# Query norms by products with a column of ones, and the low part of the hidden ahead of the block transposes

## The diff under test

The four transposes of the squares, followed by a sum over 128 columns on VectorE, become four fp32 products with a column of ones: the squares of 128 tokens are the stationary operand, the ones (128x1) the moving one, and each product leaves one column of sums in bank 2. VectorE adds the epsilon straight from bank 2. In the expert stage the low part of the hidden is made ahead of the block transposes and no longer behind them.

```diff
@@ vector, expert stage
                         hidden(m, n2, h)
+                        hidden_low(n2, h)
                         for u in units_at(n2 - BLOCK_LAG):
                             key_blocks(u)
-                        hidden_low(n2, h)
@@ vector, head stage
             def query_squares(N):
-                v.wait_ge(q_sq_turned, N + 1)
-                V.tensor_reduce(qst[:], bank[2][:].rearrange("p (i d) -> p i d", d=HD), AX.X, ALU.add).then_inc(q_summed, 1)
                 v.wait_ge(q_summed, N + 1)
-                V.tensor_scalar(qss[:], qst[:], HD * EPS, None, ALU.add).then_inc(q_sum_eps, 1)
+                V.tensor_scalar(qss[:], bank[2][:, 0:HTILES], HD * EPS, None, ALU.add).then_inc(q_sum_eps, 1)
@@ tensor, head stage
                 pe.wait_ge(q_sq, N + 1)
                 pe.wait_ge(q_lo, N + 1)
                 for i in range(HTILES):
-                    ins = tr(bank[2][:, tile_cols(i)], qsq[:, tile_cols(i)], ident[:])
-                ins.then_inc(q_sq_turned, 1)
+                    ins = mm(bank[2][:, i:i + 1], qsq[:, tile_cols(i)], ones[:], start=True, stop=True)
+                ins.then_inc(q_summed, 1)
```

More of the change, by code:

```diff
@@ L184, in flamingo @@
         wqlo = put3("wqlo", [P, KT, HD], F32R)
-        qst = put3("qst", [P, HTILES])
         qss = put3("qss", [P, HTILES])
@@ L263, in flamingo @@
         q_mm = sem("q_mm"); q_hi = sem("q_hi"); q_lo = sem("q_lo"); q_sq = sem("q_sq")
-        q_sq_turned = sem("q_sq_turned"); q_summed = sem("q_summed"); q_sum_eps = sem("q_sum_eps"); q_scaled = sem("q_scaled")
+        q_summed = sem("q_summed"); q_sum_eps = sem("q_sum_eps"); q_scaled = sem("q_scaled")
         scores_mm = sem("scores_mm"); s_max = sem("s_max"); s_bias = sem("s_bias"); s_exp = sem("s_exp")
```

## What the kernel has to compute

```python
# L0 ffn: for each expert, over the tokens x, weighted by the combine column ce
gu = x @ w_gu.T
g, u = jnp.split(gu, 2, axis=-1)
h = jax.nn.silu(g) * u
acc = acc + h @ w_d.T * ce[:, None]

# L1 attention: rmsnorm over the head's 128 features
def rmsnorm(x, g, eps=EPS):
    var = jnp.mean(jnp.square(x), axis=-1, keepdims=True)
    return x * jax.lax.rsqrt(var + eps) * g
q = rmsnorm((hidden_states @ Wq).reshape(B, Sq, H, D), gq)
k = rmsnorm((encoder_hidden_states @ Wk).reshape(B, Skv, H, D), gk)
attn = softmax(einsum("bqhd,bkhd->bhqk", q, k) * scale)
```

## Where the time went without the edit

| what | value |
|---|---|
| median of 3 runs | 570.18 us (569.52 to 571.77) |
| profiled execution, its time | 573.11 us |
| span of its profile | 571.3 us |
| TensorE matmuls busy | 549.4 us, 96% |
| VectorE busy | 434.8 us, 76% |
| ScalarE busy | 338.4 us, 59% |
| GpSimd busy | 337.8 us, 59% |
| chain that ended last: PE, DMA, DVE | 58%, 16%, 12% |
| of it the stores turned<-kblk | 16% |

### One profiled run, no edit

How to read it: one execution, slowest core, us unless ns; L and a number is a source line. 1 busy time by engine, 2 the same in 40 slices (tenths; PEclk the granted TensorE clock), 3 DMA queues, 4 the chain that set the end, 5 groups by cost and what they waited for, 6 DMA issues and landing times.

```text
span 571.3 us, 9299 instructions
## 1 busy us (share of the span) xinstructions
PE 549.4 (96%) x3013; PEld 458.4 (80%) x3013; DVE 434.8 (76%) x865; ACT 338.4 (59%) x919; POOL 337.8 (59%) x343
## 2 busy tenths in 40 slices
PE   9999999999999999997799999999999999999997
PEld 5778888888778787875688888887888888788886
DVE  3866777787678776867777788879889999964743
ACT  4878655656545654434566666666776665674332
POOL 4440767678666765504677777778788888830100
PEclk9999999999999999997899999999999999999999
DMA  7600464646456574400011111100000000000011
GB/s 251 286 1 10 115 178 130 171 153 176 141 136 195 140 185 153 140 14 11 19 56 47 48 46 47 33 21 9 20 20 21 18 20 20 10 1 1 1 38 37
DMA packets 38855, 44.55 MB, mean 78 GB/s; under 512 B 4668, under 2 KB 29948, under 8 KB 38556
## 3 DMA queue, kind: packets, MB, share of 16 engines
q1 hardware_dynamic: 38364, 44.02, 25.9%
q10 hardware_dynamic: 448, 0.01, 0.0%
HBM read 34.45 MB, written 9.57 MB: 77 GB/s over the span
## 4 chain that ended last, share of the span: by engine, by line
PE 58%; DMA 16%; DVE 12%; SPq 6%; issue 3%; ACT 3%; POOL 1%; DVEq 0%; ACTq 0%; POOLq 0%
DMA turned<-kblk 16%; PE bank L283 16%; PE bank L284 15%; PE bank L285 15%; SPq L388 6%; PE bank L1439 3%; PE bank L1413 3%; DVE smax L1075 2%; DVE qlo L1064 1%; DVE olo L1093 1%; DVE PTlo L1088 1%; PE bank L1260 1%; PE bank L1381 1%; PE bank L1286 1%; PE bank L1228 1%
## 5 line engine op out<-in xcount | busy, mean ns | idle before, releaser
L533 POOL TENSOR_TENSOR Pm<-Pm,prec 128x512 f32<-128x512 f32 x64 | 69.2, 1082 | 48.9 <-DVE nbias L1079 32.7
L757 ACT ACTIVATE Pm<-bank,nbias,qsc 128x256 f32<-128x256 f32 x128 | 71.9, 575 | 40.5 <-DVE nbias L1079 40.5
L690 ACT ACTIVATE hidhi<-hid 128x512 fp32r<-128x512 f32 x48 | 30.4, 633 | 87.4 <-DVE hid L992 85.4
L283 PE MATMUL bank<-XThi,wlo 128*128 128x512 f32 x192 | 74.8, 390 | 0.0
L284 PE MATMUL bank<-XThi,whi 128*128 128x512 f32 x192 | 74.7, 389 | 0.0
L285 PE MATMUL bank<-XTlo,whi 128*128 128x512 f32 x192 | 74.7, 389 | 0.0
L489 POOL TENSOR_TENSOR wlo<-wraw,whi 128x768 fp32r<-128x768 f32 x24 | 45.8, 1912 | 36.4 <-ACT whi L696 35.5
L988 DVE TENSOR_TENSOR act<-act,CE 128x512 f32<-128x512 f32 x48 | 50.6, 1053 | 20.6 <-ACT act L684 20.4
L996 DVE TENSOR_TENSOR hidlo<-hid,hidhi 128x512 fp32r<-128x512 f32 x48 | 48.9, 1019 | 15.2 <-ACT hidhi L690 13.0
L1075 DVE TENSOR_REDUCE smax<-bank 128x2 f32<-128x512 f32 x64 | 43.8, 685 | 12.7 <-PE bank L285 12.6
L1088 DVE TENSOR_TENSOR PTlo<-bank,PThi 128x512 fp32r<-128x512 f32 x64 | 40.9, 679 | 3.6 <-ACT PThi L762 3.6
(11 more groups left out here) (196 smaller groups left out, 1682.1 us busy)
## 6 DMA issues: line engine op xcount, KB each, us to landing
wraw<-in_moe SPq DMA_DIRECT2D x24, 384.0 KB, 7.3
turned<-kblk SPq DMA_DIRECT2D x32, 256.0 KB, 2.2
kraw<-turned SPq DMA_DIRECT2D x128, 64.0 KB, 2.0
wqraw<-in_wq SPq DMA_DIRECT2D x32, 128.0 KB, 2.1
CE<-combine SPq DMA_DIRECT2D x7, 512.0 KB
wo<-in_wo SPq DMA_DIRECT2D x1, 2048.0 KB, 13.6
wff<-in_wff SPq DMA_DIRECT2D x10, 192.0 KB, 2.5
x<-in_x SPq DMA_DIRECT2D x2, 512.0 KB, 7.3
```

The source lines that it names most:

```text
L283: mm(out, wl_, mhi, start=start, stop=False, skip_group_check=True)
L533: nc.gpsimd.tensor_tensor(pm, pm, prec[par][:, b, :].unsqueeze(2).broadcast_to([P, 2, SEQ]), ALU.mult).then_inc(s_norm, 1)
L757: act_(Pm[par][:, b, i, :], bank[4 + b][:, tile_cols(i, SEQ)], ACT.Exp, bias=nbias[:, b, i:i + 1], scale=qsc[par][:, 2 * b + i:2 * b + i + ...
```

## Measured

Run time went up by 2.2%.

| | before | after |
|---|---|---|
| median | 570.33 us (569.52 to 571.77, 4 runs) | 583.29 us (582.19 to 585.33, 4 runs) |
| ratio, 95% interval | | 1.0223 (1.0192 to 1.0254) |
| profiled execution, span | 573.11, 571.3 us | 583.55, 581.7 us |
| TensorE busy, instructions | 549.4 us, 3013 | 561.2 us, 3141 |
| VectorE busy, instructions | 434.8 us, 865 | 411.7 us, 833 |

A forecast was written before the change was run, and what follows sets the result against it. The prediction took TensorE to bound the expert stage and most heads, VectorE the last eight. VectorE's part with the expert stage was -9 us, TensorE's +2 us: 570.2 - 9 + 2 = 563; it predicted 564.5 us, 558 to 574 us.

The forecast's parts named there:

- The price of a one-column record: Head stage, TensorE: a one-column record at 0.06 to 0.08 us, four products 0.5 to 0.6 us; +2 us over some 24 heads.
- The strongest way to a slower kernel: Weight loads keep records 0.12 us apart: +0.48 us in 24 heads, +14 us against 5, 578 us at worst; slower had 0.15.
- Two records for an fp32 product: Head stage, TensorE: an fp32 product is two records, so four products are eight records and eight weight loads.
- VectorE's relief in the late heads: Last eight heads, bound by VectorE without gaps: about 0.5 us each returns before TensorE binds, -4 us.
- The first heads: Head stage: the first head and the heads around the first residual give back about 1.5 us.
- The expert stage: With hidlo ahead of the block transposes, nearly all of TensorE's 3.8 us of waits for it goes: -3.5 us.

## Review

### Why the prediction was wrong

The forecast was 564.5 us, a gain of 6 us (its terms add up to 563 us; the 1.5 us between have no term); the kernel took 13.0 us more. The main cause is TensorE's time for the new products. Each head's step holds TensorE for 0.88 us where the transposes held it for about 0.52 us, and TensorE sets the pace of most heads: they went from 7.18 to 7.54 us, and the head stage from 233.0 to 240.5 us. With the products alone the stage took the same 240.5 us.

**The price of a one-column record.** The step that failed was "I put a record at 0.06 to 0.08 us", on the ground that the columns fall away and the load stays. It measured 0.11 us. The four transposes were already that far apart, 0.12 us, with 128 moving columns each, and nothing in the profile said that the columns set this: fp32 records of 256 moving columns were 0.226 us apart, half of which is 0.11 us, so the columns explained the 0.12 us as well as the load did. The runs told the two apart: with 32 of 128 stationary columns the same eight products were 0.03 us apart and the heads back at 7.18 us; with one record for each product, in fp32r, the four held TensorE for 0.50 us and a head took 7.18 us, and that kernel took 570.40 us against 572.71 us for the one before. The strongest way to a slower kernel that was named, the load setting the pitch, was the true one, and should have had the larger chance. Its 578 us "at worst" was passed even so, although it priced the products too high, at +0.48 us a head and not 0.36 us: it set 5 us of gains against them, and the part of these that the expert stage was to give was a loss. This case's traces agree with the Trainium skill, TensorE: Matmul & The Clock Gate, section "LDWEIGHTS (loading the stationary operand)": a load's time goes by its columns, at columns / 1.2 ns; as an estimate from that, 107 ns for 128 and 27 ns for 32, against 0.11 and 0.03 us here.

**Two records for an fp32 product.** Right: 256 records for 128 products, where a transpose of fp32 is one. This doubled the number of loads, and so 8 x 0.11 us stands against 4 x 0.12 us.

**VectorE's relief in the late heads.** The prediction took the last eight heads to be bound by VectorE since it ran without gaps, and to give 0.5 us each, 4 us. With the sum left out and the transposes kept the last seven gave 1.2 us. As read from the timeline, a head is a loop over three engines: scores, maximum, bias, exponential, `qlo`, then the squares' step and the context on TensorE, then the next scores. The sum stands outside that loop, between `PTlo` (the low part of the transposed probabilities) and the next maximum. Taken out, it left VectorE waiting in three of the seven, for the residual's product (1.12 and 0.47 us) or for ScalarE (2.12 us, before 1.18 us), and these gave nothing. Two gave 0.3 us each and left a wait of 0.54 us for TensorE's scores. The last two gave 0.3 us each with VectorE still without a gap: the casts and normalisations behind the sum took 0.5 to 0.6 us longer than before, now beside GpSimd's making of the keys' low part. The prediction took VectorE's later work at an unchanged price and the scores as ready. In the changed kernel the last seven heads took 56.3 us against 55.2 us: the added TensorE time lies in the loop, and more than ate the relief.

**The first heads.** Right in size, but the cause is shown only in part: 1.5 us was forecast for them and the heads around the first residual; the first two steps alone gave 1.5 us in the changed kernel (6.82 and 6.10 us, before 7.32 and 7.10 us) and 2.2 us with the sum left out. In the first step VectorE's part can be read: with the clock at 1.00 throughout it, it took 7.15 us with the order alone changed and 6.45 us without the sum. The second step can't be put down to VectorE alone: TensorE's granted clock was 0.71 from 280 to 284 us in the kernel before, within that step, and 1.00 there in the other two. No profile has the sum without that fall, so what it cost stays open; to match the forecast here was partly luck. The heads around the first residual gave none (8.66 us with the sum left out, before 8.65 us).

**The expert stage.** Forecast at -3.5 us; the order changed alone made the kernel 3.5 us slower (ratio 1.0061, 1.0027 to 1.0096). The failed step was that with the low part first "nearly all of this goes" and nothing comes back. The waits for the store did fall, 9.5 to 3.3 us on VectorE, but the low part then has to wait for ScalarE's high part each time, 35.1 us against 13.0 us. Each such wait delays the transpose, and behind it the next half's product and the high part that hangs on it; this chain is read from the timeline and was not tried apart. In the stretch before the first long store a tile took 8.20 us before and 8.50 us after (`hidlo` at 95.71 and 128.49 us, after at 97.52 and 131.52 us, four tiles each). The longest tile did become shorter, 11.18 us before and 9.74 us after, which is the gain that the prediction saw. It looked at what stood ahead of `hidlo` in four places and not at what filled the wait in the other 28.

The sum, as the traces show it: +7.5 us in the heads and +2.6 us ahead of them, against the forecast's +2 - 5.5 and -3.5 us. Between single executions the arrival at the first `qlo` varies, 269.0 to 272.7 us in kernels whose expert stage was not touched; the 3.5 us of the run with the order alone rests on its ten executions beside 25 of the kernel before, and not on that one number.

### What to carry to other kernels

Price a product on TensorE by its records and by the larger of the load of the stationary columns and the passage of the moving ones (here 0.11 us for 128 stationary columns, 0.23 us for 512 moving ones in fp32r). A full 128-column stationary operand used once for a single column cost 0.11 us a record, about as much as a transpose (0.12 us), and in fp32, with two records each, four products took 0.88 us against 0.52 us for four transposes. If sums over partitions are wanted with the data stationary, make the product in a type that needs one record, where its precision is enough (0.50 us in fp32r). Putting the many values on the moving side was not tried; an estimate from fp32 records of 256 moving columns, 0.226 us apart, gives 4 x 0.226 = 0.9 us for 512 columns, no gain. An engine without gaps may still give back little: follow the loop from one step to the next, and look beside which other engine's work the rest will then run. Before work is put in front of other work to end a rare wait, look what fills the frequent one.

### What the runs showed of the hardware that was not expected

The clock of TensorE fell in a place that depends on the kernel. It is granted at 1.00, the level of 2.4 GHz, nearly throughout the head stage; at its start the engine waits much. In all seven profiles the clock is at half, 1.2 GHz, for 3 to 10 us between 264 and 278 us. In four of them it came down for one more stretch just as TensorE had become continuously busy, and the kernel before is one of these. Before (stretch, total, then busy time of PE, PEld, DVE, ACT and POOL, and the granted clock):

```profile
280.00:284.00 4.00, 4.00 (x21) 3.68 (x21) 2.75 (x7) 1.20 (x4) 2.43 (x3) 0.71 0.11 33
```

With 32 stationary columns:

```profile
280.00:284.00 4.00, 2.55 (x22) 1.83 (x20) 3.08 (x8) 3.46 (x9) 3.22 (x4) 1.00 0.11 33
284.00:288.00 4.00, 3.88 (x24) 3.79 (x22) 1.03 (x4) 1.48 (x5) 2.10 (x3) 0.59 0.35 101
288.00:292.00 4.00, 4.00 (x26) 3.51 (x25) 3.37 (x9) 2.89 (x8) 2.21 (x3) 0.98 0.05 14
```

A mean of 0.59 over 4 us is most of it at 1.2 GHz. The head in it took 8.67 us and not 7.18 us, which cost 1.5 us; the fp32r kernel had the same at 288 to 292 us, at a clock of 0.59. The kernel with the order alone had it from 282 to 286 us, at 0.58, in the second step as the kernel before. The changed kernel, the one with the products alone and the one without the sum had no second fall. Ahead of the falls TensorE had been busy for 1.15 of 4 us (276 to 280 us) in the kernel before and for 2.55 of 4 us with the narrow products; without the sum it was busy for 2.66 of 4 us from 280 to 284 us, and the clock stayed at 1.00 up to 296 us.

So the profiles' head stages don't compare to the last us: 232.2 us (narrow), 232.3 us (fp32r), 233.0 us (before) and 232.8 us (order alone) each hold such a fall, 229.6, 240.5 and 240.5 us do not. The 7.5 us that the products cost is thus, if anything, too small, since the kernel before had a fall and the changed kernel had none; from the third step on it is 9.0 us. How often the fall comes in the other executions, and whether it makes up all that the narrow products' ratio lacks, stays open.
